# A macaron layer (feed-forward, latent attention, feed-forward) in Bass: the second norm's first turned tiles moved inside the first feed-forward layer, with other places for the K and V projections, the PSUM banks and the ranking of tokens

### What is the reference?

```python
# x: (8, 1024, 512) float32; 16 heads of 32, latent of 64
def _L0_ffn_ref(x, w_router, w_block):        # B, L, D = x.shape
    k = max(1, int(L * 0.75))
    scores = jnp.einsum('bld,d->bl', x, w_router)
    _, top_idx = jax.lax.top_k(scores, k)
    selected = jnp.take_along_axis(x, top_idx[:, :, None], axis=1)
    processed = jax.nn.gelu(jnp.einsum('bkd,de->bke', selected, w_block))
    return x.at[jnp.arange(B)[:, None], top_idx].set(processed)

def _L0_attn_ref(hidden_states, Wq, Wk_down, Wv_down, q_to_latent, v_up, Wout):
    Q = (hidden_states @ Wq.T).reshape(b, t, h, d)
    latent_k, latent_v = hidden_states @ Wk_down.T, hidden_states @ Wv_down.T
    q_lat = jnp.einsum('bthd,hdl->bthl', Q, q_to_latent)
    logits = jnp.einsum('bthl,bsl->bhts', q_lat, latent_k) / math.sqrt(l)
    logits = jnp.where(causal, logits, -1e30)
    attn = jax.nn.softmax(logits, axis=-1)
    ctx_lat = jnp.einsum('bhts,bsl->bhtl', attn, latent_v)
    heads = jnp.einsum('bhtl,hld->bthd', ctx_lat, v_up)
    return heads.reshape(b, t, h * d) @ Wout.T

x = x + 0.5 * _L0_ffn_ref(_layernorm(x), w_router, w_block)
x = x + _L0_attn_ref(_layernorm(x), ...)
x = x + 0.5 * _L0_ffn_ref(_layernorm(x), w_router, w_block)
```

### Which lines change?

Only `program_order()` and the table of PSUM banks change; every event is done once, as before. In `opening` the splitting of the block weights (WS 0) goes behind the score rows, the ranking goes ahead of all the layer's tiles, and WS 1 and WS 2 behind the ranking. In `project` the turned tiles 0 and 1 stand ahead of the layer's tile 7, the left-over work of the attention is spread otherwise, and the K and V pairs stand one place earlier among the Q projections and maxima. In `back` both score rows stand behind the layer's tile 2, four tiles are ranked there instead of two, and the two NM stand together behind the dot products. The banks of the first layer's tiles from 2 on, and of what shares its ring, follow the order in which the attention's last units leave them.

```diff
--- before.py
+++ after.py
@@ -128,12 +128,11 @@
             for i in range(TC * c, TC * (c + 1)):
                 out += stats(0, 0, i)
             out += scales(0, 0, c)
-        out += [("WC", 0), ("WS", 0)] + sum([raw(0, i) for i in range(TC, NT)], [])
+        out += [("WC", 0)] + sum([raw(0, i) for i in range(TC, NT)], [])
         for i in range(NT):
             out += dot(0, 0, i)
-        out += layer(0, 0, 0) + layer(0, 0, 1) + [("SC", 0, 0, 0), ("SC", 0, 0, 1), ("WS", 1), ("WS", 2)]
-        out += [("RT", 0, 0, i) for i in range(NT)]
-        for i in range(2, NT):
+        out += [("SC", 0, 0, 0), ("SC", 0, 0, 1), ("WS", 0)] + [("RT", 0, 0, i) for i in range(NT)] + [("WS", 1), ("WS", 2)]
+        for i in range(NT):
             out += layer(0, 0, i)
         out += [("RF", 0, 0)] + [("GX", 0, 0, i) for i in range(NT)]
         out += summed(0, 0) + summed(0, 1) + summed(0, 2) + summed(0, 3)
@@ -162,10 +161,9 @@
         out += layer(0, b, 2) + layer(0, b, 3) + summed(b, 0) + summed(b, 1)
         out += layer(0, b, 4) + summed(b, 2) + summed(b, 3) + scales(1, b, 0)
         out += layer(0, b, 5) + summed(b, 4) + [("NO", 1, b, 0)]
-        out += layer(0, b, 6) + summed(b, 5) + [("NO", 1, b, 1)] + layer(0, b, 7)
-        after = [summed(b, 6), [], [], summed(b, 7) + scales(1, b, 1)]
-        for i in range(TC):
-            out += [("T", 1, b, i)] + ([("NO", 1, b, i + 2)] if i + 2 < TC else []) + left[i] + after[i]
+        out += [("NO", 1, b, 1)] + layer(0, b, 6) + [("T", 1, b, 0), ("NO", 1, b, 2), ("T", 1, b, 1), ("NO", 1, b, 3)]
+        out += summed(b, 5) + layer(0, b, 7) + left[0] + [("T", 1, b, 2)] + summed(b, 6) + left[1] + [("T", 1, b, 3)]
+        out += left[2] + left[3] + summed(b, 7) + scales(1, b, 1)
         out += [("LAT", b, 0), ("XS", b, 0), ("NO", 1, b, 4), ("NO", 1, b, 5)]
         out += [("Q", b, 0, 0), ("Q", b, 1, 0), ("K", b, 0, 0), ("V", b, 0), ("T", 1, b, 4), ("NO", 1, b, 6)]
         out += [("Q", b, 2, 0), ("T", 1, b, 5), ("NO", 1, b, 7), ("T", 1, b, 6)] + maxima(b, 0, 7)
@@ -174,11 +172,12 @@
         splits = [[("HS", b - 1, g, c)] for c in range(NC) for g in range(NQ)]
         keys = [[("K", b, n // NC, n % NC)] for n in range(NT)]
         loads = [[("W2", b - 1, "o", g)] for g in range(NQ)]
-        out += [("Q", b, 0, 1)] + loads[0] + keys[1] + [("V", b, 1)] + splits[0] + splits[1]
-        out += [("Q", b, 1, 1)] + loads[1] + maxima(b, 0, 0) + splits[2] + [("Q", b, 2, 1)] + loads[2] + maxima(b, 0, 1) + splits[3]
-        out += keys[2] + [("V", b, 2), ("Q", b, 3, 1)] + loads[3] + maxima(b, 0, 2) + keys[3] + [("V", b, 3)] + splits[4]
-        out += keys[4] + [("V", b, 4)] + splits[5] + maxima(b, 0, 3) + keys[5] + [("V", b, 5)] + splits[6]
-        out += keys[6] + [("V", b, 6)] + splits[7] + maxima(b, 0, 4) + keys[7] + [("V", b, 7)]
+        pairs = [keys[n] + [("V", b, n)] for n in range(NT)]
+        out += [("Q", b, 0, 1)] + loads[0] + pairs[1] + splits[0] + splits[1]
+        out += [("Q", b, 1, 1)] + loads[1] + maxima(b, 0, 0) + pairs[2] + splits[2]
+        out += [("Q", b, 2, 1)] + loads[2] + maxima(b, 0, 1) + pairs[3] + splits[3]
+        out += [("Q", b, 3, 1)] + loads[3] + maxima(b, 0, 2) + pairs[4] + splits[4] + pairs[5] + splits[5]
+        out += maxima(b, 0, 3) + pairs[6] + splits[6] + maxima(b, 0, 4) + pairs[7] + splits[7]
         return out
 
     def maxima(b, g, u):
@@ -247,13 +246,13 @@
             return [("O", b, i)] + stats(2, b, i)
 
         out = added(0) + added(1) + turn(0) + more(maxima, 5) + added(2) + turn(1) + added(3) + turn(2)
-        out += scales(2, b, 0) + added(4) + turn(3) + more(maxima, 6) + added(5) + turn(4) + dot(1, b, 0)
+        out += [("VA", 2, b, 0), ("RS", 2, b, 0)] + added(4) + turn(3) + more(maxima, 6) + added(5) + turn(4) + dot(1, b, 0)
         out += added(6) + turn(5) + more(gathered, 1) + dot(1, b, 1) + added(7) + turn(6) + more(gathered, 0) + more(turned, 1)
         out += ([("W2", b + 2, "q", 0)] if b + 2 < B else [])
-        out += scales(2, b, 1) + layer(1, b, 0) + turn(7) + more(turned, 0) + dot(1, b, 2) + dot(1, b, 3) + dot(1, b, 4)
-        out += layer(1, b, 1) + [("SC", 1, b, 0)] + dot(1, b, 5) + dot(1, b, 6)
-        out += layer(1, b, 2) + dot(1, b, 7) + layer(1, b, 3) + [("SC", 1, b, 1)]
-        out += layer(1, b, 4) + [("RT", 1, b, 0), ("RT", 1, b, 1)] + layer(1, b, 5)
+        out += [("VA", 2, b, 1), ("RS", 2, b, 1)] + layer(1, b, 0) + turn(7) + more(turned, 0) + dot(1, b, 2) + dot(1, b, 3)
+        out += dot(1, b, 4) + layer(1, b, 1) + dot(1, b, 5) + dot(1, b, 6) + dot(1, b, 7) + [("NM", 2, b, 0), ("NM", 2, b, 1)]
+        out += layer(1, b, 2) + [("SC", 1, b, 0), ("SC", 1, b, 1), ("RT", 1, b, 0)] + layer(1, b, 3) + [("RT", 1, b, 1)]
+        out += layer(1, b, 4) + [("RT", 1, b, 2)] + layer(1, b, 5) + [("RT", 1, b, 3)]
         return out
 
     def closing(b, left):
@@ -292,8 +291,8 @@
         if b > 0:
 
 
-            groups[0][0] += [("F", 1, b - 1, 6), ("RT", 1, b - 1, 2), ("RT", 1, b - 1, 3)]
-            groups[0][1] += [("F", 1, b - 1, 7), ("G", 1, b - 1, 6), ("G", 1, b - 1, 7), ("RT", 1, b - 1, 4), ("RT", 1, b - 1, 5)]
+            groups[0][0] += [("F", 1, b - 1, 6), ("RT", 1, b - 1, 4)]
+            groups[0][1] += [("F", 1, b - 1, 7), ("G", 1, b - 1, 6), ("G", 1, b - 1, 7), ("RT", 1, b - 1, 5)]
             groups[0][2] += [("RT", 1, b - 1, 6)]
             groups[0][3] += [("RT", 1, b - 1, 7)]
             tail = ending(b - 1)
@@ -386,10 +385,15 @@
     def earlier_users(own):
         return [users[n] for n in own if n in users]
 
+
+    behind, turns = list(range(6)), 0
+
     for e in sched:
         k = e[0]
         if e in beside_of and k != "V":
             continue
+        if k == "F" and e[1] == 0 and e[3] == 2:
+            behind, turns = queue[1:5] + queue[:1] + queue[5:], 0
         if k == "S":
             one = beside[e]
             if e in begun:
@@ -426,7 +430,8 @@
         elif k in ("PV", "DEN"):
             own = banks[e] = [6 + (k == "DEN")]
         elif k == "WC" or (k in ("SC", "F") and e[1] == 0) or (k == "T" and e[1] == 1 and e[3] < TC):
-            own = banks[e] = take("G", 0, 6, 1)
+            own = banks[e] = [behind[turns % 6]]
+            turns += 1
         elif (k == "T" and e[1] == 1) or k in ("LAT", "Q", "K", "V"):
             own = banks[e] = take("H", 0, 8, 1)
         elif k == "F" and e[3] >= 6 and e[2] + 1 < B:
```

### What does the profiler show before the change?

The page is one execution under the profiler, slowest core; times in us unless marked ns, Lnnn a source line. Parts: engine busy times, 40 slices in busy tenths (PEclk is TensorE's granted clock), DMA queues, the critical chain, the costliest instruction groups (busy, mean ns, idle before and its releaser), DMA issues.

```text
span 2320.8 us, 52537 instructions
## 1 busy us (share of the span) xinstructions
PE 2143.9 (92%) x21256; PEld 1305.3 (56%) x21256; DVE 1762.1 (76%) x5017; ACT 1099.7 (47%) x1942; POOL 490.1 (21%) x574
## 2 busy tenths in 40 slices
PE   5689999999999999999999999999999999999997
PEld 4444477545774456744566446764466544765446
DVE  6668857887678876798778886788857888578747
ACT  3335643556425554255543565445643456435562
POOL 3101212123112231023210232112221113121132
PEclk8789999999999999999999999999999999999999
DMA  4301021210312103021021211212021120212000
GB/s 140 145 1 37 4 73 48 99 39 2 99 48 74 38 18 94 38 74 39 20 91 38 75 39 36 74 56 67 29 69 41 66 83 2 73 37 74 2 2 37
DMA packets 71934, 123.16 MB, mean 53 GB/s; under 512 B 2832, under 2 KB 33040, under 8 KB 67600
## 3 DMA queue, kind: packets, MB, share of 16 engines
q1 hardware_dynamic: 71696, 119.81, 15.0%
HBM read 81.53 MB, written 37.75 MB: 51 GB/s over the span
## 4 chain that ended last, share of the span: by engine, by line
PE 77%; DVE 12%; ACT 5%; issue 4%; POOL 1%; DMA 1%; DVEq 0%; POOLq 0%; SPq 0%; ACTq 0%
PE psum L871 27%; PE psum L884 18%; PE psum L1011 11%; PE psum L1018 10%; PE psum L887 5%; DVE part L1160 3%; ACT pr L851 3%; PE psum L898 2%; DVE psum L1162 2%; PE psum L923 2%; DVE junk L1110 1%; DVE junk L1112 1%; PE psum L965 1%; DVE junk L1095 1%; DVE qk L1149 1%
## 5 line engine op out<-in xcount | busy, mean ns | idle before, releaser
L851 ACT ACTIVATE pr<-psum 128x512 f32<-128x512 f32 x1152 | 617.7, 597 | 528.9 <-PE psum L887 528.8
L884 PE MATMUL psum<-qk,qk 32*128 32x512 f32 (+3 forms) x4608 | 516.1, 370 | 62.6 <-DVE part L1160 26.7
L1162 DVE CUSTOM_DVE_ANT_0 psum<-psum,mask_b 128x512 f32<-128x512 f32 (+3 forms) x1024 | 473.1, 522 | 106.0 <-PE psum L898 104.0
L884 PEld LDWEIGHTS psum<-qk,qk 32*128 32x128 f32 x4608 | 318.6, 186 | 385.7 <-ACT pr L851 339.0
L898 PE MATMUL psum<-qk,qk 32*128 32x512 f32 (+3 forms) x4608 | 511.8, 370 | 21.5 <-DVE part L1160 18.8
L1160 DVE TENSOR_REDUCE part<-psum 128x1 f32<-128x512 f32 x512 | 325.1, 681 | 56.0 <-PE psum L898 53.7
L898 PEld LDWEIGHTS psum<-qk,qk 32*128 32x128 f32 x4608 | 311.2, 186 | 43.9 <-DVE part L1160 23.0
L1011 PE MATMUL psum<-pr,v_sb 128*32 128x512 f32 (+3 forms) x3072 | 314.1, 504 | 1.6 <-ACT ht L753 1.6
L1018 PE MATMUL psum<-pr,ones 128*32 128x512 f32 (+3 forms) x3072 | 306.8, 494 | 0.0
L745 POOL TENSOR_SCALAR_AFFINE_SELECT pr<-pr 128x512 f32<-128x512 f32 x256 | 161.6, 650 | 563.0 <-ACT pr L851 561.0
L871 PE MATMUL psum<-wb_h,nt_h 128*128 128x512 f32 x512 | 207.6, 405 | 16.2 <-DVE wb_l L1059 12.3
(11 more groups left out here) (116 smaller groups left out, 3372.8 us busy)
## 6 DMA issues: line engine op xcount, KB each, us to landing
nt_raw<-x_turned_dram SPq DMA_DIRECT2D x16, 1024.0 KB, 6.8
x<-x_dram SPq DMA_DIRECT2D x16, 1024.0 KB, 7.1
spill_x<-x SPq DMA_DIRECT2D x16, 1024.0 KB, 4.7
x<-spill_x SPq DMA_DIRECT2D x16, 1024.0 KB, 6.6
out_dram<-x SPq DMA_DIRECT2D x14, 1024.0 KB, 5.1
w_h<-scratch_o SPq DMA_DIRECT2D x28, 256.0 KB, 3.1
w_l<-scratch_o SPq DMA_DIRECT2D x28, 256.0 KB, 3.3
w_h<-scratch_q SPq DMA_DIRECT2D x6, 1024.0 KB, 4.9
```

What stands on the lines that cost most here:

```text
L851: nc.scalar.activation(pr_of(b, g, u)[:, 2 * p + place, :], bank(e, place), ACT.Exp, scale=SCALE).then_inc(exp_ready, 1)
L884: eng.matmul(o, (k_h, k_h, k_l)[t][own, P * j:P * (j + 1)], (q_h, q_l, q_h)[t][own, queries], start=(t == 0 and at == 0), stop=False, skip ...
L1162: m = nc.vector.tensor_tensor_reduce(scores, scores, mask_b[:, BANK - w:BANK], 1.0, FAR, ALU.add, ALU.max, top_of)
```

### How long did it take before?

| | |
|---|---|
| time, median of 3 runs | 2322.88 us (2321.43 to 2325.64) |
| the profiled execution: its own time | 2322.91 us |
| its span in the trace | 2320.8 us |
| TensorE (PE) busy | 2143.9 us (92%) |
| VectorE (DVE) busy | 1762.1 us (76%) |
| ScalarE (ACT) busy | 1099.7 us (47%) |
| GpSimd (POOL) busy | 490.1 us (21%) |
| granted TensorE clock, mean over the span | 0.974 of full speed |
| chain that ended last | PE 77%, DVE 12%, ACT 5%, issue 4% |

### Did it help?

Run time stayed within half a per cent, down by 0.32%.

The changed kernel took 2312.97 us (median of 6 runs, 2309.93 to 2316.76) against 2322.15 us for the kernel before in the same series: a ratio of 0.9968, 95% interval 0.9956 to 0.9979. By the medians it is faster by 9.2 us, where 25 us were forecast; the ratio and its interval, taken over both sets of runs, stand for 4.9 to 10.2 us. Its profiled execution took 2314.84 us.

The account below looks back on a forecast made before the run. TensorE, busy 92% of the span, was taken as the bound, so only its waits, ended by VectorE, could shrink. Terms of 21, 5, 3 and 1 us sum to 30, less 5 returning: 25 us, 2298 us, between 2287 and 2313 us.

Parts of the forecast that it names:

- the ranking: End of the back part: ranking starts some 2 us sooner, four tiles fit ahead of the first maxima; 21 us in seven batches.
- K and V: K and V pairs one place earlier: one copy fewer behind the last Q, about 0.7 us per batch, 5 us in all.
- the turned tiles: Turned tiles inside the layer: takes away the 0.51 us wait ahead of the latent projection, at most 3 us in seven.
- the opening: Opening: layer starts later and TensorE's 12.30 us wait grows, but ranking and VectorE's sums end earlier; gain of 1 us.
- waits that come back: Whole span: some gain returns as waits for the exponentials or for other banks; 5 us taken off.
- the term of 3 us: End of the back part, per batch: 3 us of TensorE's 3.6 us wait for VectorE expected back.
- The way to slower: Ranking overruns first maxima, 1.5 us per batch; opening holds up ScalarE, 4 us; K/V gains lost: 2337 us; slower chance 0.05.

### Why was the prediction right in direction and wrong in size?

The main cause of the measured outcome: TensorE's first two waits at the start of each attention were shortened, but only from 3.62 to 2.49 us in most batches, because ScalarE's two table loads and the ranking that still stood there each hold TensorE to nearly the same moment; ranking four tiles instead of two ahead of the attention gained 6.6 us by itself (2314.94 against 2321.53 us). A new order of the first batch's work took 3.8 us by the medians (5.7 to 6.2 us in the traces) off the gain, and the rest of the change gave the remainder. With the table loads alone taken away the changed kernel took 2314.7 us, with the ranking of tiles 4 to 7 alone left out 2302.18 us, and with both 2293.21 us, against 2312.97 us.

The forecast of 25 us was 21 us for the ranking, 5 for K and V, 3 for the turned tiles and 1 for the opening, less 5 for waits that come back. The ranking fell short by 14 us, K and V by 7 us and the opening by 5 to 7 us. The turned tiles gave 3 us more, and 5 us came from the order of the banks, which was not in the sum.

**Ranking four tiles ahead of the attention: right mechanism, three times too large.** The prediction gave back 3 us of the 3.6 us of waits in each of seven batches, 21 us in all; measured alone it was 6.6 us. That four tiles would be ranked ahead of the first maxima came true: in the second batch VectorE is done with the fourth tile and stands 1.64 us before the first reduction of the maxima. The failed step is the term of 3 us. It took the waits that name VectorE as all VectorE's, and its 5 us for waits that come back were too few: over the whole span the waits for the exponentials grew by 10.6 us. The kernel after shows that ScalarE stood just behind (timeline of ScalarE, sixth batch).

```profile
1543.46 1.28 ACT L809 ACT_TABLE_LOAD   x1
1544.76 1.27 ACT L809 ACTIVATE act_b<-psum,rstd 128x512 f32<-128x512 f32 x2
1546.05 1.28 ACT L856 ACT_TABLE_LOAD   x1
1547.34 1.09 ACT L856 ACTIVATE pr<-psum 128x512 f32<-128x512 f32 x2
```

Two gelus between exponentials cost two loads of 1.28 us, and the exponentials that start at 1547.34 us free the banks for which TensorE waits 1.57 us. So the first wait of 1.79 us could lose 0.22 us, and the second fell from 1.83 to 0.92 us: 1.1 us a batch, 8 us in seven. Of the 3.62 us only 2.0 us were there to be had, since 1.60 us (0.69 for the exponentials, 0.91 for the reductions) stay with the ranking and the table loads gone. The Trainium skill, in ScalarE: Activation LUTs, section What ACT_TABLE_LOAD costs, gives about 1283 ns for the load, which this trace bears out, and about 1380 ns of drain besides, 2.66 us in all for a switch. Here the gelu follows the end of the load by 0.02 us and the second load follows the gelus by 0.02 us, so the whole switch took 1.3 us in this stretch; the measurement decides.

**The ranking that stayed costs more than the waits show.** Tiles 4 to 7 are still ranked among the first maxima of the attention. At full clock the stretch from the 1st to the 24th exponential took 28.46 us with them and 26.72 us without, 1.7 us a batch, although the first two waits were the same; TensorE meets the rest as a third wait for VectorE, 1.56 us long. Over seven batches the stretch lost 5.0 us through the change, and 23 us more with the ranking and the table loads gone: about 18 us of that is there at full clock (28.46 against 25.84 us a batch), and the rest, about 5 us, goes with the clock.

**The clock was left out of the sum.** Behind the waits the granted clock fell to half (1.2 GHz) in all seven batches of the kernel before and of the kernel after: 0.50 of full speed from 1550 to 1553 us of the kernel after, behind 3 us in which TensorE was busy 1.14 us. So the change won nothing back there. How much of it depends on the waits stays open: with the ranking alone moved the same two waits were followed by full clock in two of seven batches, and with waits of 0.69 and 0.91 us in six of seven. The Trainium skill, in TensorE: Matmul & The Clock Gate, section HAM oscillation — how this bites in real kernels, tells of waits for DMA behind each of which the clock falls back to half and the next work starts cold. The 0.50 of this trace agrees with the half rate, but the waits here are for other engines and short, and the clock fell behind most of them and not all.

**K and V one place earlier: wrong sign.** The prediction counted 5 us of gain, since one copy fewer would crowd behind the last Q. Each batch lost 0.3 us. The waits in this stretch of the second batch, before and after:

```profile
PE psum L898 <- DVE part L1160: 2.5, 2, 1.4
```

```profile
PE psum L903 <- DVE part L1165: 1.4, 1, 1.4
PE psum L903 <- ACT v_sb L758: 1.2, 1, 1.2
```

One of the two waits for VectorE went as foreseen, and a wait of 1.2 us for ScalarE's copy of V out of its bank took its place. Over the span the waits for VectorE there fell by 7.6 us and those for the copies of V grew by 8.1 us. The step that failed is again that only one engine was asked. No run was made of this part alone; the two traces show the 0.3 us in every batch.

**Turned tiles and banks: right, and larger than counted.** At most 3 us were counted, for the wait of 0.51 us ahead of the latent projection. That wait is gone, and the stretch gained 0.8 us a batch, 5.6 us in all. The order of the banks, which the prediction did not count, gave 5.2 us: in four batches TensorE no longer stands for a bank that a gelu of tile 0 has yet to free (0.69 to 1.27 us of wait, up to 1.6 us in the event times). Neither part was run alone: the two sizes come from two traces laid side by side.

**Opening: wrong sign.** The prediction counted a gain of 1 us because the ranking ends earlier. It did end earlier (VectorE's selection starts at 52.87 instead of 55.53 us), but that was of no use: the norm needs VectorE to be past a split of weights whose first half is a copy on ScalarE, and that copy stands in line behind the last gelu of a layer that now starts 10.1 us later and ends 12.3 us later. VectorE waited 8.97 us for it. With the old opening put back the kernel took 2309.18 us against 2312.97 us. The Trainium skill, in TensorE: Matmul & The Clock Gate, section Architectural detail: the array is 16× 32×32, not 1× 128×128, calls the queues of ScalarE and VectorE strictly first in, first out; both waits here, 13.55 us on ScalarE for the split of the small weights ahead of the first gelu and 8.97 us on VectorE for the copy, are such an instruction at the head of a line with ready work behind it.

**The way to slower** did not come about in the batches. Its half on the opening, ScalarE held up behind the split of small weights, was the true one: 13.55 us of idle time, and about the 4 us that it named.

### What carries over to other kernels?

When a wait names one engine, look up in the same rows when every other holder of the same banks gets done: the gain is the distance to the next one, not the length of the wait. Where two engines tie, an experiment that relieves one can show nothing (here 2314.7 against 2313.0 us without the table loads), so relieve each and both before calling either innocent. Before a gain is put down to the clock, compare batches in which the clock stayed full in both kernels. In a start-up phase follow each engine's line in order: work moved ahead on one engine is worth nothing if a later instruction of that engine waits for a partner that was pushed back.

### What did the runs show of the hardware?

Behind the same waits the clock did not always do the same. Waits of 1.57 and 0.92 us at the start of an attention were followed by half clock in seven of seven batches of the changed kernel, in five of seven with the ranking alone moved and in six of seven without the ranking of tiles 4 to 7; waits of 0.69 and 0.91 us in the same place in one of seven. The half clock lasted 3.4 us in some batches and 6.8 us in others, with nothing in the program differing, which is also why single traces disagree by 1 to 2 us about one batch.

What the half clock costs depends on what stands behind TensorE. Where VectorE held the stretch anyway, 3.4 us of it cost nothing (28.45 to 28.48 us against 28.46 us at full clock). Where the ranking was left out they cost 1.4 us (28.06 to 28.08 against 26.72 us).

A switch of ScalarE's table between exp and gelu took 1.3 us, the load of 1.28 us and next to nothing around it.
